# Self messages on GpSimd, weights one unit ahead, at the end of a graph attention

## The edit

GpSimd issues the first four gathers, and then per unit the self message (the product of the own rows with the self weights) and the gather of the unit four ahead. VectorE no longer forms the self message, and it forms the weights of unit v+1 ahead of the product and the sum of unit v.

```diff
                 @block.gpsimd
                 def _(e):
-                    for v in range(NU):
+                    def gather(v):
                         if v >= GR:
                             e.wait_ge(s_mul, v - GR + 1)
                         e.indirect_dma_start(got[v % GR][0:BP, :, :].rearrange("p a f -> p (a f)"), None, rows_d,
                                              bass.IndirectOffsetOnAxis(ap=at_i[0:BP, v:v + 1], axis=0))\
                          .then_inc(s_got[v % GR], 16)
+
+                    def self_message(v):
+                        g, q = UNITS[v]
+                        n0 = g * BD + q * UD
+                        e.wait_ge(s_w, 2 * v + 2)
+                        if v > 1:
+                            e.wait_ge(s_add, v - 1)
+                        h4 = own_h[0:BP, n0:n0 + UD, :].unsqueeze(2)
+                        w4 = selfw[v % 2][0:BP, :].rearrange("p (d a) -> p d a", a=HEADS).unsqueeze(3)
+                        e.tensor_tensor(selfm[v % 2][0:BP, :, :].rearrange("p (d a) f -> p d a f", a=HEADS),
+                                        bc(h4, [BP, UD, HEADS, D]), bc(w4, [BP, UD, HEADS, D]), ALU.mult)\
+                         .then_inc(s_self, 1)
+
+                    for v in range(GR):
+                        gather(v)
+                    for v in range(NU):
+                        self_message(v)
+                        if v + GR < NU:
+                            gather(v + GR)
...
                     def messages(v):
-                        g, q = UNITS[v]
-                        n0 = g * BD + q * UD
                         if v > 1:
                             e.wait_ge(s_t, UD * (v - 1))
                         e.tensor_tensor(scaled[v % 2][0:BP, :, :], got[v % GR][0:BP, :, 0:D],
                                         bc(den[v % 2][0:BP, :].unsqueeze(2), [BP, UH, D]), ALU.mult).then_inc(s_mul, 1)
-                        e.wait_ge(s_w, 2 * v + 2)
-                        h4 = own_h[0:BP, n0:n0 + UD, :].unsqueeze(2)
-                        w4 = selfw[v % 2][0:BP, :].rearrange("p (d a) -> p d a", a=HEADS).unsqueeze(3)
-                        e.tensor_tensor(selfm[v % 2][0:BP, :, :].rearrange("p (d a) f -> p d a f", a=HEADS),
-                                        bc(h4, [BP, UD, HEADS, D]), bc(w4, [BP, UD, HEADS, D]), ALU.mult)\
-                         .then_inc(s_self, 1)
                         e.wait_ge(s_mul, v + 1)
                         e.wait_ge(s_self, v + 1)
...
                     step_down(0)
                     for v in range(NU):
-                        weights(v)
+                        if v == 0:
+                            weights(0)
                         if v + 1 < NU:
                             step_down(v + 1)
+                            weights(v + 1)
                         messages(v)
```

## The computation

```python
src = jnp.concatenate([edge_index[0], loops])
dst = jnp.concatenate([edge_index[1], loops])
e = a_src[src] + a_dst[dst]
...
m = jax.ops.segment_max(e, dst, num_segments=n)
e = jnp.exp(e - m[dst])
s = jax.ops.segment_sum(e, dst, num_segments=n)
alpha = e / (s[dst] + SM_EPS)
msg = alpha[:, :, None] * h[src]
out = jax.ops.segment_sum(msg, dst, num_segments=n)
att_out = out.mean(axis=1) + bias_att
```

## Baseline

| | before |
|---|---|
| time, median of 3 runs | 7973.17 us (7971.29 to 7974.04) |
| profiled execution, its own time | 7974.17 us |
| span of its profile | 7972.4 us |
| stage that is changed | from 5578 to 5727 us |
| TensorE busy from 5630 to 5660 us | 30.00 of 30.00 us, granted clock 0.50 |
| VectorE busy there | 29.27 of 30.00 us |
| GpSimd busy there | 9.38 of 30.00 us |
| VectorE product or sum of 98x2048 | 2.28 to 2.29 us each, three per unit |
| the gathers L2529 | the first four 0.94 to 0.97 us, then 2.73 us |
| VectorE tensor_tensor of 128x448 in the next stage, alone | 0.62 us |

### Its profile

The page is one execution under the profiler, slowest core; times in us unless marked ns, Lnnn a source line. Parts: engine busy times, 40 slices in busy tenths (PEclk is TensorE's granted clock), DMA queues, the critical chain, the costliest instruction groups (busy, mean ns, idle before and its releaser), DMA issues. The chain is left out here.

```text
span 7972.4 us, 124252 instructions
## 1 busy us (share of the span) xinstructions
PE 4723.5 (59%) x31076; PEld 3597.7 (45%) x31077; DVE 5540.8 (69%) x15828; ACT 4137.7 (52%) x10358; POOL 5618.4 (70%) x5198
## 2 busy tenths in 40 slices
PE   5988888888769999757777777777830000000001
PEld 2555555455448888646666666666720000000001
DVE  6999999999879999669999999999831111111111
ACT  4777777777647777445555555554222222222221
POOL 3888888888846565667777777773257777777776
PEclk9999999999979999756666666666555555555555
DMA  4444444444321111233333333332312222212221
GB/s 122 72 72 73 73 73 73 72 72 73 48 83 24 24 24 24 32 67 66 64 64 64 64 65 65 64 64 49 92 44 54 54 52 52 52 52 52 53 55 48
DMA packets 631346, 476.60 MB, mean 60 GB/s; under 512 B 521569, under 2 KB 537902, under 8 KB 621240
## 3 DMA queue, kind: packets, MB, share of 16 engines
q0 software_dynamic: 291520, 196.13, 19.8%
q1 hardware_dynamic: 337430, 272.89, 11.5%
q10 hardware_dynamic: 2304, 6.55, 0.2%
HBM read 293.20 MB, written 181.97 MB: 60 GB/s over the span
## 5 line engine op out<-in xcount | busy, mean ns | idle before, releaser
L966 POOL DMA_INDIRECT acc<-val,idx x1116 | 1722.5, 1543 | 398.3 <-issue 318.2
L2195 POOL DMA_INDIRECT tile_rows<-att_row_table,src_by_tile x1620 | 1529.3, 944 | 509.2 <-issue 490.1
L1237 POOL DMA_INDIRECT rows_l<-relation_table,idx x1612 | 1525.6, 946 | 508.9 <-issue 491.0
L739 PE MATMUL banks<-part 128*128 128x490 bf16 (+1 forms) x7440 | 1569.6, 366 | 218.2 <-DVE part L821 218.2
L1252 DVE TENSOR_TENSOR_SCAN sums_by_feature<-same_by_feature,banks 128x1728 f32<-128x1728 f32 x62 | 232.7, 3754 | 1787.9 <-ACT same_by_feature L1210 1787.9
L2965 PE MATMUL banks<-run,link 128*128 128x64 f32 x98 | 21.1, 422 | 2039.2 <-PEq L1198 2039.2
L2316 PE MATMUL banks<-tile_rows,prob 128*128 x4032 | 849.1, 378 | 542.6 <-DVE kept_l L2414 541.4
L739 PEld LDWEIGHTS banks<-part 128*128 128x128 bf16 x7440 | 693.8, 97 | 996.6 <-DVE part L821 280.6
L2316 PEld LDWEIGHTS banks<-tile_rows,prob 128*128 128x128 f32 x4032 | 764.4, 283 | 641.2 <-issue 641.2
L2965 PEld LDWEIGHTS banks<-run,link 128*128 128x128 f32 x98 | 21.0, 333 | 2039.9 <-issue 2039.9
L897 ACT ACTIVATE digit_distance<-iota_row,dst_digits_negated 128x128 bf16<-128x128 f32 (+1 forms) x3224 | 868.8, 357 | 2.1 <-ACT dst_digits_negated L886 0.2
(11 more groups left out here) (409 smaller groups left out, 10031.8 us busy)
## 6 DMA issues: line engine op xcount, KB each, us to landing
src_rows<-src_by_column SPq DMA_DIRECT2D x63, 1152.0 KB, 5.9
piece_sums<-kept_l SPq DMA_DIRECT2D x252, 264.0 KB
running_sums<-run SPq DMA_DIRECT2D x62, 832.0 KB, 3.6
attr<-in_edge_attr SPq DMA_DIRECT2D x61, 624.0 KB, 3.8
tile_rows<-att_row_table,src_by_tile POOLq DMA_INDIRECT x1620
rows_l<-relation_table,idx POOLq DMA_INDIRECT x1612, 2.4
acc<-val,idx POOLq DMA_INDIRECT x1116, 3.2
gathered_rows<-h_table,gathered_index POOLq DMA_INDIRECT x600
```

The lines of the kernel that those rows point to most:

```text
L739: last = e.matmul(ps[a][:, 0:ZW[a]], place0[(h * NZ + m) % 2][:, a, :], spread0[(h * NZ + m) % 2][n].rearrange("p b f -> p (b f)")[:, 0:ZW ...
L966: e.indirect_dma_start(acc_d[k], bass.IndirectOffsetOnAxis(ap=idx[h][:, r:r + 1], axis=0), val[h][:, r, :], None, compute_op=ALU.add).then ...
L1237: e.indirect_dma_start(gbuf[h][:, r, :], None, table, bass.IndirectOffsetOnAxis(ap=idx[h][:, r:r + 1], axis=0))\
L2195: e.indirect_dma_start(to, None, hx_d, bass.IndirectOffsetOnAxis(ap=src_col[:, t:t + 1], axis=0))\
```

## Expected

TensorE was taken to bound the stage before, at 7.89 us per unit; VectorE's loop would then take about 11.1. About 14 units give +45 us, the last ones a few, the head 1 back: about +46, 8019 us, range 7993 to 8048.

## Timing with the edit

New time over old: 1.0043, so close to no change.

The changed kernel takes 8007.21 us (median of 8 runs, 8000.94 to 8010.05), the kernel before 7972.23 us (8 runs, 7970.81 to 7974.04). The ratio is 1.0043 with a 95% interval of 1.0032 to 1.0054: 35 us, or 0.43%, slower. The profiled execution has a span of 8001.7 us.

A forecast was written before the change was run, and what follows sets the result against it.

The forecast's parts named there:

- TensorE bounds the stage, and relieving VectorE cannot help: TensorE's transposes and matmuls run gapless, one unit every 7.89 us; shortening VectorE alone only starts the first transposes earlier.
- the head: Before the first transposes: 2.29 us of product leave and 1.1 us of weights enter, about 1 us won.
- The weights one unit ahead wait for a late exponential: VectorE's loop: 3.64 us from addition to exponential's end, plus weights 1.1, product 2.2, addition 2.3: about 9.3 us.
- the forecast said 7994 us: Case with the exponential's wait alone in VectorE's loop: about +21 us.
- GpSimd and VectorE exclude each other: GpSimd's self message, up to 5.2 us, fills 0.45 to 5.6 us after VectorE's addition, longer than the 3.64 us wait.
- 11.1 us per unit: VectorE's loop: self message until 5.6 us after the addition, then 1.1 + 2.2 + 2.3; 3.2 us more per unit.
- 14 units at that pace: About 14 units of the stage each take 3.2 us more, +45 us.
- a few us more: Last three units, no gather between: the self message comes between VectorE's product and addition; size given only as these words.

The follow-up runs named there:

- e5_exp_early: The changed kernel with all products on GpSimd, ScalarE issuing exp(v+2) ahead of its copies of unit v instead of behind them: 8009.8 us against 7981.48 (ratio 1.0034).

## Looking back

### Why the prediction was right

The forecast was a slowdown to 8019 us, range 7993 to 8048: TensorE bounds the stage, so a relieved VectorE gains nothing, and the new order puts two waits into VectorE's loop, one for a late exponential and one for GpSimd. The kernel takes 8007.21 us against 7972.23. The mechanism was right and the cost 11 us too high.

The main cause of the slowdown is that GpSimd's product and VectorE's operations with two SBUF inputs did not run at the same time (one of 0.21 us took 0.93, one of 2.29 us took 5.59), so the moved product was not taken out of VectorE's loop but put in its way: between the transposes of two successive units lie 9.91 us instead of 7.89. GpSimd's product takes 3.63 us where VectorE's took 2.29, and it stands behind a gather (GpSimd fetching the sums of a later unit), in a closed loop with VectorE:

- VectorE's product ends at 5602.48, GpSimd's gather runs from 5602.77 to 5605.63;
- GpSimd's product follows from 5605.65 to 5609.28;
- VectorE's first weight operation can end only then (5609.35), the other weights follow, the next product starts at 5610.09 and ends at 5612.37, 9.89 us after the last one.

TensorE needs 7.89 us per unit, so each of these units is 2.0 us longer than it needs (the profile shows 1.75 us of it as idle, since the ends of matmuls are modelled). With the exponential issued early and all else as in the changed kernel, the unit still took 9.91 us: this loop alone sets the pace of 11 of the 15 distances between units. With GpSimd's product cut to 32 of 2048 elements it fell to 9.19 us, which is what the late exponential costs alone; with both changes made it was 7.89 us.

Point by point:

- **TensorE bounds the stage, and relieving VectorE cannot help: right, and shown.** With both delays removed (nearly no product, early exponential) VectorE had 22 us of work in 30, and the unit still took 7.89 us with TensorE busy 30.00 of 30.00; the stage was 147.80 us against 148.57 before. Only the head, the time to the first transposes, was to be won, and it fell from 21.66 to 20.19 us. The edit's share is 0.9 us, as forecast (1 us); the rest is an earlier arrival of gathered rows.
- **The weights one unit ahead wait for a late exponential: right.** ScalarE issues it behind its copies of the unit before, 3.58 us after the addition. With this order alone, and the self message left on VectorE, the unit took 11.46 us and the kernel 8028.4 us against 7976.07. In the changed kernel this wait lies in the shadow of GpSimd's product, and costs extra only in the units without a gather. This order with the product left on VectorE costs more than the whole change does (stage +51.8 against +35.2 us): once VectorE waits for the exponential, 2.8 us of GpSimd's 3.63 fall into that wait (the product from 5605.65, the exponential until 5608.38). For the wait without any product in the way, the forecast said 7994 us; with nearly no product the kernel took 7990.01 us.
- **GpSimd and VectorE exclude each other: right.** It was read from a pair of 448-element operations in the next stage (0.62 us became 1.54), and it holds for operations with two SBUF inputs: a reduction in that stage kept its 0.62 us beside GpSimd. In the changed kernel an addition of 2.29 us took 5.59 us beside GpSimd's product. With the product moved to GpSimd and the weights left where they were, the unit took 9.15 us and the stage 16.6 us more.
- **11.1 us per unit: a term was mis-sized.** The forecast scaled GpSimd's time by length from 1.13 us for 448 elements to 5.2 us for 2048; it took 3.63. It let the gather end 0.45 us after the addition; it ended 0.83 us after it, mostly because a gather starts 0.29 us behind the product that releases it, which the forecast left out. Its own terms also add up to a little more than it wrote: 0.45 + 5.2 + 1.1 + 2.2 + 2.3 = 11.25. By the trace, 0.83 us to the end of the gather, 0.02 to the product, 3.63 for it, and 5.42 from its end to the end of the next addition make 9.90 us.
- **14 units at that pace, and "a few us more" for the last ones: roughly counted.** Of the 14 distances 11 have a gather in them and three have not. The forecast put those three at about 3 x 3.2 us and 2 more, 11.6 us over TensorE's pace; they took 13.19, 12.49 and 12.48 us, 14.5 us over it, two fifths of the whole loss. There GpSimd has no gather to issue and starts its product just behind the start of VectorE's, so that it comes between VectorE's product and addition, and the exponential's wait adds to it in full: with an early exponential two of the three took 9.29 us. So the forecast was 13 us too high for the 11 and 3 us too low for the three; the errors offset in small part.

The sum by the measured terms: 11 x 2.01 + 14.5 - 1.5 = 35.1 us; the stage grew by 35.2 us. That the time grew by 35.0 us, so nearly the same, is luck: its interval is 26 to 43 us.

The two delays do not add. Removing the wait alone left +29.3 us of the stage's 35.2, removing the product alone +17.1 us, removing both -0.8 us. What was not tried is an order in which GpSimd's product falls wholly into time that VectorE spends waiting; since TensorE bounds the stage at 7.89 us per unit, it could give back the loss and win no more than the head.

### What to carry to other kernels

Before work is taken off an engine, look at whether another one runs without a gap at the same period: here VectorE's period of 7.88 us and TensorE's of 7.89 us looked like one bound and were two; with VectorE cut to 22 us of work in 30 the period stayed 7.89 us. A GpSimd operation with two SBUF inputs beside VectorE operations with two SBUF inputs was not parallel work here: 2.29, 3.63 and 2.29 us, 8.21 in sum, took 7.91 us from the start of VectorE's product to the end of its addition. Add such durations, and look at which of them will be in the way of which. In the profile this shows as a longer operation and not as idle time (2.29 us became 5.59, 0.21 us became 0.93 or 4.12), so that the busy time of both engines overstates their work. Preparing something a unit ahead helps only if its inputs are also produced a unit ahead: follow each input to the place in its engine's order where it is issued.

### What the runs showed of the hardware

- GpSimd's product of 98x2048 fp32 elements took 3.62 to 3.64 us where VectorE did not hold it up (changed kernel and e5_exp_early), 1.77 ns per element of a partition, and its products of 128x448 in the next stage of the kernel before 1.12 to 1.13 us, 2.5 ns per element. Scaled by length from the shorter one the long product comes to 5.2 us, 1.6 us more than it took. Why the two differ was not tested.
- Beside GpSimd not every VectorE operation took longer. In the next stage of the kernel before, an operation with both inputs in SBUF (L2762, at 5753.14) took 1.54 us instead of 0.62 beside GpSimd's 1.13 us. One with an input in PSUM (L2749, 5759.77 to 5760.38) took 0.61 us within GpSimd's operation from 5759.40 to 5760.53, and 0.62 us at 5749.03 with none beside it. A reduction with one input (L2723, at 5739.66) took 0.62 us within GpSimd's operation from 5739.17 to 5740.61.
- The gather of 98 rows took GpSimd 0.94 to 0.98 us where it met no two-input VectorE operation and 2.72 to 3.06 us where it started during one, and then it ended 0.80 to 0.85 us after that operation did, in all seven traces. So its issue lasted 1.8 to 2.1 us longer there, while VectorE's operation was not lengthened by it (2.28 to 2.29 us in both cases).
- With the exponential early (e5_exp_early), a VectorE operation of 32 elements, issued at 5633.76, went behind a GpSimd product that started at 5634.19, 0.43 us later, and ended 4.12 us after its issue, 0.05 us behind the product. So by the recorded start times the one that started first was not the first to run. A gather ran on GpSimd until 5634.17. That VectorE was held up by the gather first and then by the product is a guess that no run tested, and one row speaks against it: in the kernel before, VectorE's addition of 2.29 us started at 5637.32, with the gather on GpSimd until 5638.04, and was not lengthened. The spans that the profile gives for GpSimd are rough, so a product that began earlier than recorded is not excluded either. The cause stays open.
